# Block transposes on VectorE, one element at a time, and staged weight loads in a five-layer attention kernel

### What is the reference?

```python
# layer 3
q = layer_norm(query, gq, betaq); c = layer_norm(context, gkv, betakv)
Q = (q @ Wq + bq)...;  K = (c @ Wk + bk)...;  V = (c @ Wv + bv)...     # 16 heads of 16
attn = softmax(Q K^T / sqrt(16));  out = attn V, heads side by side
return query + out @ Wo + bo
# layer 4
q = query @ Wq + bq;  k = key_in @ Wk + bk;  v = key_in @ Wv + bv
scores = clip(ALPHA * (scores * mask) + (1 - ALPHA) * scores, -50, 50)
out = context @ Wo + bo
return layer_norm(query + out, gamma, beta)
```

### Which lines change?

In layers 3 and 4 `values` writes its columns in another arrangement. VectorE then transposes the 128 x 512 result from PSUM in 32 x 32 blocks (`blocks`), divides by the sums, and transposes the 128 x 256 result in blocks again into the operand of `o`. The steps `attended` and `zT` on TensorE and `values` and `zT` on ScalarE are gone for these two layers. The rows of the output weights and value biases are reordered on the host to fit. The value bias is multiplied by the output weights once, at the start, and added to the output bias (`bo`).

The orders of all engines and the string of banks are new: elements 4 to 7 come in one at a time, while others are still in earlier layers. The first attention's query and key weights become two loads. The later weight loads, the rotary tables and two thirds of the row constants are each issued only when the keys of given elements of layers 0 and 1 have been computed.

```diff
-WEIGHTS = [("qk0", 2 * 512), ("v0", 2 * 256), ("qk1", 2 * 512), ("v1", 2 * 256), ("fc1", 2 * 256), ("fc2", 2 * 256),
+WEIGHTS = [("q0", 2 * 256), ("k0", 2 * 256), ("v0", 2 * 256), ("qk1", 2 * 512), ("v1", 2 * 256), ("fc1", 2 * 256),
+           ("fc2", 2 * 256),
...
-LOADS = [("first", "qk0", "qk0"), ("v0", "v0", "v0"), ("second", "qk1", "fc2"), ("third", "q2", "kv2"),
-         ("last", "qk3", "o4"),
-         ("o2", "o2", "o2"), ("gate", "gate", "up"), ("down", "down", "down")]
+LOADS = [("q0", "q0", "q0"), ("k0", "k0", "k0"), ("v0", "v0", "v0"), ("second", "qk1", "fc2"), ("third", "q2", "kv2"),
+         ("o2", "o2", "o2"), ("gate", "gate", "up"), ("down", "down", "down"), ("fourth", "qk3", "o3"),
+         ("last", "qk4", "o4")]
...
+
+            def output_biases(b):
+
+                pe.wait_ge(sem("vb_wide"), 4)
+                ready("o3")
+                ready("o4")
+                ps = begin("bo", b)
+                for a in range(2):
+                    last = product(ps[:, a * D:(a + 1) * D], lambda c: vb_wide[:, a, c, :],
+                                   lambda c: W(f"o{3 + a}")[:, c, :], C)
+                end(last, "bo", b)
...
                 once(pe, sem("exp_done"), unit(a, b, U - 1) + 1)
                 slot = TURN_OF[a, b] % 2
                 ps = begin(f"v{a}", b)
+                pairs = ps.rearrange("p (c r e q) -> p c e r q", c=C, r=R, e=PAIR)
                 for u in range(U):
+                    cols = ps[:, u * S:(u + 1) * S] if a < 2 else pairs[:, u // PAIR, u % PAIR, :, :]
                     for k in range(HU):
-                        last = nc.tensor.matmul(ps[32 * k:32 * k + 32, u * S:(u + 1) * S],
-                                                v16[:, b % G, HU * u + k, :], probT[:, slot, u, k, :],
-                                                start=True, stop=True)
+                        last = nc.tensor.matmul(cols[32 * k:32 * k + 32], v16[:, b % G, HU * u + k, :],
+                                                probT[:, slot, u, k, :], start=True, stop=True)
                 end(last, f"v{a}", b)
...
-                    read_out(pe, f"zT{a}", b)
+                    pe.wait_ge(sem(f"turned{a}"), b + 1)
                     ps = begin(f"o{a}", b)
                     end(product(ps[:, 0:D], lambda c: actT[:, g, c, :], lambda c: W(f"o{a}")[:, c, :], C),
...
+            def by_blocks(a, b):
+
+                g = b % G
+                read_out(dve, f"v{a}", b)
+                read_out(dve, f"m{a}", b)
+                cells = flipped[:, g, :].rearrange("p (x w) -> p x w", w=VW)
+                link(nc.vector.reciprocal(rden[:, g, :], cells[:, :, 16]))
+                link(nc.vector.tensor_tensor(zn[:, g, :].rearrange("p (x d) -> p x d", d=16), cells[:, :, 0:16],
+                                             rden[:, g, :].unsqueeze(2).to_broadcast([P, H, 16]), ALU.mult))
+                nc.vector.transpose(actT[:, g, 0:2, :].rearrange("p c s -> p (c s)"), zn[:, g, :])\
+                    .then_inc(sem(f"turned{a}"), 1)
+
...
+                    once(dve, sem("su_vecs"), 16)
+                    for a in range(2):
+                        for c in range(C):
+                            nc.vector.tensor_copy(vb_wide[:, a, c, :], col(f"bv{3 + a}", c).to_broadcast([P, P]))\
+                                .then_inc(sem("vb_wide"), 1)
+                elif name == "bo":
+                    once(dve, row_sem("bo3"), 16)
+                    ps = take(dve, "bo", b)
+                    nc.vector.tensor_tensor(row("bo3"), ps[:, 0:D], row("bo3"), ALU.add).then_inc(sem("bo_ready"), 1)
+                    release(nc.vector.tensor_tensor(row("bo4"), ps[:, D:2 * D], row("bo4"), ALU.add), "bo", b)
+                    nc.vector.nop().then_inc(sem("bo_ready"), 1)
...
+                elif name == "blocks":
+                    ps = take(dve, f"v{a}", b)
+                    release(nc.vector.transpose(flipped[:, g, :], ps), f"v{a}", b)
+                elif name == "attended" and a > 2:
+                    by_blocks(a, b)
...
-                at, end = W_OFF["qk0"][0], sum(W_OFF["qk0"])
-                qk0, qk0_d = (t[:, at:end].rearrange("p (c n) -> p c n", c=C) for t in (w_sb, w_d))
-                sp.dma_start(qk0[:, :, 0:D], qk0_d[:, :, 0:D]).then_inc(sem("w_first"), 16)
+                fetch(*LOADS[0])
                 sp.dma_start(consts[:, 0:SMALL], consts_d[:, 0:SMALL]).then_inc(sem("su_small"), 16)
-                sp.dma_start(qk0[:, :, D:2 * D], qk0_d[:, :, D:2 * D]).then_inc(sem("w_first_keys"), 16)
                 fetch(*LOADS[1])
-                sp.dma_start(consts[:, SMALL:C_ALL], consts_d[:, SMALL:C_ALL]).then_inc(sem("su_cols"), 16)
+                fetch(*LOADS[2])
+                sp.dma_start(consts[:, SMALL:ROPE], consts_d[:, SMALL:ROPE]).then_inc(sem("su_cols"), 16)
                 sp.dma_start(actT[:, 1:G, 2:4, :].rearrange("p g c s -> p g (c s)"),
                              xT_d[1:G].rearrange("b p c s -> p b (c s)")).then_inc(sem("xT_first"), 16)
                 sp.dma_start(x_in[:, :, :], x_d[0:G].rearrange("b p x -> p b x")).then_inc(sem("x_in_first"), 16)
                 sp.dma_start(cols_sb[:, :], cols_d).then_inc(sem("su_vecs"), 16)
                 sp.dma_start(ctx[:, :, :], ctx_d[0:G].rearrange("b p x -> p b x")).then_inc(sem("ctx_first"), 16)
-                fetch(*LOADS[2])
-                sp.dma_start(rows_sb[:, :], rows_d).then_inc(sem("su_rows"), 16)
                 fetch(*LOADS[3])
+                sp.dma_start(rows_sb[:, 0:EARLY], rows_d[:, 0:EARLY]).then_inc(sem("rows_early"), 16)
+                sp.dma_start(mask3[:, :, :], mask3_d[0:G].rearrange("b o p x -> p (b o) x"))\
+                    .then_inc(sem("mask3_first"), 16)
+                keys_made(0, 2)
+                sp.dma_start(consts[:, ROPE:C_ALL], consts_d[:, ROPE:C_ALL]).then_inc(sem("su_rope"), 16)
+                sp.dma_start(rows_sb[:, EARLY:MIDDLE], rows_d[:, EARLY:MIDDLE]).then_inc(sem("rows_middle"), 16)
+                keys_made(0, 3)
+                fetch(*LOADS[4])
+                keys_made(1, 0)
                 sp.dma_start(mask1[:, :, :], mask1_d[0:G].rearrange("b o p x -> p (b o) x"))\
                     .then_inc(sem("mask1_first"), 16)
-                for load in LOADS[4:]:
-                    fetch(*load)
+                fetch(*LOADS[8])
+                fetch(*LOADS[9])
+                sp.dma_start(rows_sb[:, MIDDLE:R_ALL], rows_d[:, MIDDLE:R_ALL]).then_inc(sem("rows_late"), 16)
+                fetch(*LOADS[5])
+                keys_made(1, 1)
+                fetch(*LOADS[6])
+                keys_made(1, 2)
+                fetch(*LOADS[7])
                 sp.dma_start(ctxT[:, :, :, :].rearrange("p g c s -> p g (c s)"),
                              ctxT_d[0:G].rearrange("b p c s -> p b (c s)")).then_inc(sem("ctxT_first"), 16)
-                sp.dma_start(mask3[:, :, :], mask3_d[0:G].rearrange("b o p x -> p (b o) x"))\
-                    .then_inc(sem("mask3_first"), 16)
...
+def rows_by_block(w):
+
+    return w.reshape((C, PAIR, HU, D // H) + w.shape[1:]).swapaxes(1, 2).reshape(w.shape)
```

The order of TensorE where element 4 enters, first as it was, then as it is:

```diff
-        "tr.4.0.1 queries.4.0.0 attended.3.0.2 queries.4.0.1 lift.3.0.3 flip.3.0.3 shift.3.0.3 zT.3.0.2 keys.4.0.1 "
-        "o.3.0.2 nat.4.0.0 values.3.0.3 tr.4.0.2 keys.4.0.2 attended.3.0.3 queries.0.0.4 queries.4.0.2 nat.4.0.1 "
...
+        "tr.4.0.0 tr.3.0.1 out2.2.0.2 queries.4.0.0 queries.3.0.1 turn.2.2.2 turn.2.3.2 nat.4.0.0 x2T.1.0.3 "
+        "keys.3.0.1 h.1.0.3 queries.0.0.4 out2.2.1.2 nat.3.0.1 values.4.0.0 o2.2.0.2 flip.3.0.1 lift.3.0.1 keys.0.0.4 "
```

More of the change, by code:

```diff
@@ L76 @@
 SMALL = C_OFF["ident"][0]
+ROPE = C_OFF["cosq"][0]
+EARLY, MIDDLE = R_OFF["ln2g"][0], R_OFF["bo3"][0]
 ORDERS = {
@@ L273 @@
 BANKS = (
-    "0101212112020100012010010211221211211212033030200203223023221323212310312101302102103032023032232301"
-    "0310132321312323123222313102121021203030202323232010102100121033030313013013033012310100101320101230"
-    "2032232230120101020213003303301012233232112121313312310130130301131010330310132032031123121301201102"
-    "120012001010313123210120201321223231213010101323232321010221323323121312312213123132"
-)
-LOADS = [("first", "qk0", "qk0"), ("v0", "v0", "v0"), ("second", "qk1", "fc2"), ("third", "q2", "kv2"),
-         ("last", "qk3", "o4"),
-         ("o2", "o2", "o2"), ("gate", "gate", "up"), ("down", "down", "down")]
+    "0102112121212033003033010330303303030131030003123133123133132303123231132013231031030323232030203032"
+    "3220321230130132303212332312312322321303013020220231213121021032321311313223231232312132020303023223"
+    "2012313210301101001030130310010132323023203033020203023032023113022120232002311012102103230202323233"
+    "20202320020321212303010130102332010102112212112121122"
+)
+LOADS = [("q0", "q0", "q0"), ("k0", "k0", "k0"), ("v0", "v0", "v0"), ("second", "qk1", "fc2"), ("third", "q2", "kv2"),
+         ("o2", "o2", "o2"), ("gate", "gate", "up"), ("down", "down", "down"), ("fourth", "qk3", "o3"),
```

(38 more changed lines are left out.)

### Where does the old version spend its time?

The page is one execution under the profiler, slowest core; times in us unless marked ns, Lnnn a source line. Parts: engine busy times, 40 slices in busy tenths (PEclk is TensorE's granted clock), DMA queues, the critical chain, the costliest instruction groups (busy, mean ns, idle before and its releaser), DMA issues.

```text
span 535.0 us, 15270 instructions; the slowest of 8 cores (531.0 to 535.0 us)
## 1 busy us (share of the span) xinstructions
PE 500.4 (94%) x6280; PEld 419.7 (78%) x6280; DVE 324.4 (61%) x1066; ACT 300.6 (56%) x882; POOL 167.7 (31%) x330
## 2 busy tenths in 40 slices
PE   4978988999999999999999998999999999999974
PEld 3866776898697899888877777897988779988653
DVE  0665777999424334455887878784772622534875
ACT  1524555477767433568746664575757835347671
POOL 3322312678734001010004421774727401000001
PEclk9989999999999999999999999999999999999998
DMA  8996000010000000010001000000000000000000
GB/s 205 335 333 224 2 2 3 11 26 17 7 1 15 12 1 21 21 32 26 7 18 32 8 11 2 2 2 1 1 4 2 1 1 0 2 3 1 11 1 31
DMA packets 9990, 19.23 MB, mean 36 GB/s; under 512 B 960, under 2 KB 8768, under 8 KB 9024
## 3 DMA queue, kind: packets, MB, share of 16 engines
q1 hardware_dynamic: 9920, 18.25, 10.9%
HBM read 17.20 MB, written 1.05 MB: 34 GB/s over the span
## 4 chain that ended last, share of the span: by engine, by line
PE 62%; DVE 5%; ACT 4%; POOL 2%; issue 1%; ACTq 0%; DVEq 0%; POOLq 0%
PE gen_ps L525 39%; PE gen_ps L517 7%; PE scores_ps L643 3%; PE gen_ps L697 3%; PE scores_ps L621 3%; PE gen_ps L709 3%; PE scores_ps L617 2%; ACT wide L856 1%; POOL prob L1039 1%; ACT probT L831 1%; DVE probT L1150 1%; PE scores_ps L679 1%; ACT probT L834 1%; POOL wide L1025 1%; ACT wide L807 1%
## 5 line engine op out<-in xcount | busy, mean ns | idle before, releaser
L525 PE MATMUL gen_ps<-actT,w_sb 128*128 128x128 f32 x1344 | 171.8, 281 | 10.1 <-DMA w_sb<-weights_dram 7.5
L525 PEld LDWEIGHTS gen_ps<-actT,w_sb 128*128 128x128 f32 x1344 | 160.9, 194 | 18.0 <-issue 8.5
L957 POOL TENSOR_TENSOR rstd<-ve,consts 128x1 f32<-128x1 f32 x56 | 32.3, 579 | 174.1 <-DVE ve L1114 143.9
L1154 DVE TENSOR_REDUCE words<-scores_ps 128x4 f32<-128x512 f32 x96 | 60.5, 682 | 17.3 <-PE scores_ps L621 17.1
L831 ACT ACTIVATE probT<-scores_ps 128x512 f32<-128x512 f32 x96 | 50.8, 609 | 30.8 <-PE scores_ps L679 30.8
L525 PE MATMUL gen_ps<-w_sb,actT 128*128 128x256 f32 x224 | 59.2, 390 | 0.8 <-ACT actT L894 0.7
L525 PE MATMUL gen_ps<-w_sb,wide 128*128 128x256 f32 x256 | 58.1, 380 | 0.4 <-ACT wide L807 0.4
L1039 POOL TENSOR_SCALAR prob<-prob,rden 128x128 f32<-128x128 f32 x128 | 45.6, 376 | 34.7 <-DVE rden L1212 34.3
L525 PEld LDWEIGHTS gen_ps<-w_sb,wide 128*128 128x128 f32 x256 | 47.8, 190 | 6.6 <-ACT wide L807 0.5
L807 ACT ACTIVATE wide<-gen_ps 128x512 f32<-128x512 f32 x48 | 28.7, 597 | 39.5 <-PE gen_ps L697 29.1
L838 ACT ACTIVATE prob<-prob,negmax 128x128 f32<-128x128 f32 x128 | 49.5, 394 | 2.1 <-DVE negmax L1142 2.1
(11 more groups left out here) (122 smaller groups left out, 791.9 us busy)
## 6 DMA issues: line engine op xcount, KB each, us to landing
w_sb<-weights_dram SPq DMA_DIRECT2D x2, 2048.0 KB, 30.3
w_sb<-weights_dram SPq DMA_DIRECT2D x2, 1024.0 KB, 32.8
w_sb<-weights_dram SPq DMA_DIRECT2D x1, 1536.0 KB, 19.9
rows_sb<-rows_dram SPq DMA_DIRECT2D x1, 1408.0 KB, 16.6
w_sb<-weights_dram SPq DMA_DIRECT2D x1, 1280.0 KB, 13.0
out_dram<-res SPq DMA_DIRECT2D x8, 128.0 KB, 1.8
w_sb<-weights_dram SPq DMA_DIRECT2D x3, 256.0 KB, 5.4
actT<-xT_dram SPq DMA_DIRECT2D x5, 128.0 KB, 2.1
```

Of the source, the lines that this page charges most:

```text
L525: last = nc.tensor.matmul(ps, lhsT(c), rhs(c), start=(c == 0), stop=(c == chunks - 1))
L957: nc.gpsimd.tensor_tensor(dst, src, const("expo")[:, 0:width], ALU.pow)\
L1154: ins = nc.vector.tensor_reduce(top[:, u, :], ps, AX.X, ALU.max, negate=True)
```

### How long did it take before?

| | |
|---|---|
| median of 3 runs | 538.82 us (537.35 to 539.39) |
| the profiled execution's own time | 536.83 us |
| its span, slowest core | 535.0 us |
| TensorE (PE) busy | 500.4 us, 94% |
| VectorE (DVE) busy | 324.4 us, 61% |
| ScalarE (ACT) busy | 300.6 us, 56% |
| GpSimd (POOL) busy | 167.7 us, 31% |
| instructions | 15270 |

### Did it help?

The edit hardly moved the run time (-0.28%).

The changed kernel takes 536.77 us in the median (535.54 us at best), the kernel before 538.37 us in the same rounds. The ratio is 0.9972, with a 95% interval from 0.9958 to 0.9985: a gain of 0.3%, 1.5 us, where 20 us were forecast. One of its 13 runs took 581.0 us, with the cores of one half of the chip at a granted clock of 0.87 to 0.92; such runs stand in the medians given here, but in no ratio.

The account below looks back on a forecast made before the run. TensorE was taken to set the pace in the middle, between 107 and 481 us. Sum: 538.8 - 16.9 + 1.0 - 3 - 1.5 = 518.4, taken as 518 us, 8 times in 10 between 509 and 527.

Parts of the forecast that it names:

- The transposes taken out: Layers 3 and 4 and before the last projections, on TensorE: 10.2 and 6.7 us of transposes go, together 16.9 us.
- The bias product: Folded biases on TensorE, once: four products 256 columns wide, at twice 0.128 us each, add 1.0 us.
- Staged loads and one element at a time: First 80 us, TensorE idle for 14.3 us: smaller, staged loads and elements entering singly give back 2 to 4 us.
- The last chain: Last 40 us, TensorE idle for 11.5 us: two fewer crossings between engines shorten the chain, worth 1 to 2 us.
- That VectorE can carry the transposes: VectorE, 16 attentions: at most 1.4 us each, 22 us in all, carried by an engine busy 324 of 535 us.
- the new order find TensorE something to do in the middle: Between 107 and 481 us: work taken off TensorE saves time nearly one for one if the order keeps it occupied.
- the strongest adverse case: Five layers interleaved: late hand-overs and weights idle TensorE over 20 us more, clock falls, 543 us; slower by over 0.5%: 0.03.

### Why was the prediction wrong?

**The main cause.** The change brings in a small product early in TensorE's fixed order, value biases times output weights, and at the same time holds those weights back until the first keys of layer 1 are made. TensorE stands still before it, for 5.25 to 6.00 us on four of the eight cores, and its clock falls to half. With the five waits between the loads taken out (the ungated loads below) the kernel took 529.4 us instead of 536.8; with only the output weights issued earlier it took 530.5 us. This turned a gain of 1.7% into one of 0.3%. It is the largest cause that a run isolates, but 7.3 of the 18.4 us between the forecast of 518.4 and the result: without it the kernel would still be 11 us above the forecast.

**The transposes taken out: right.** 16.9 us of TensorE's busy time were forecast to go, 16.7 us went.

**The bias product: mis-sized, and its wait left out.** It was taken as 1.0 us; it takes 1.97 us at full clock, since its four float32 products are eight instructions in the trace and the share used was that of one instruction. The wait ahead of it was not in the sum at all, though the change had both halves: the product's step right after the scores of layer 1's first element, and the weights' load behind a wait for that element's keys.

**Staged loads and one element at a time were to give back 2 to 4 us at the start: wrong in sign.** TensorE's idle time in the first 80 us rose from 14.3 to 19.8 us. With ungated loads it was 15.2 us (64.77 us busy), still not below the 14.3 of before.

**The last chain was to get shorter, worth 1 to 2 us: wrong in sign.** From 480 us on TensorE was idle for 11.5 us before and 15.6 us after. With ungated loads it was 15.8 us there (31.44 of 47.2 us busy), at a clock of 0.82 instead of 0.95. Only two elements' layers 3 and 4 are left at the end, and VectorE's softmax steps and transposes alternate with short products. Two crossings fewer in the chain did not make up for that.

**That VectorE can carry the transposes was read from its busy share of 61%: right in the new order, but not for that reason.** With the same 18.5 us of transposes set into the old order of steps, the kernel took 563.3 us, 25 us more than before, because VectorE's fixed queue came late to the transpose that frees the PSUM bank. With ScalarE emptying the bank it took 547.4 us. VectorE carries them in the new order, in which TensorE waits for it for 5 us instead of 31. The rewritten order and banks, with ungated loads, are worth 34 us beside the block transposes (563.3 against 529.4). The forecast asked only that the new order find TensorE something to do in the middle, and there it was right: TensorE's idle time between 100 and 440 us fell from 6.8 to 2.6 us.

**The sum, from the slowest cores.** The work taken off is 16.7 - 2.0 = 14.7 us. The measured change of TensorE's busy time is -6.3 us, so 8.4 us came back as longer instructions; the mean granted clock fell from 0.989 to 0.969 of full speed, which over 535 us would be 10.7 us if TensorE never stood idle. Idle time adds 6.4 us. -14.7 + 8.4 + 6.4 = 0.1 us, as the spans have it (535.0 and 535.1). For the same three terms the forecast had -15.9, nothing, and -4.5 us: 1.2 us of the miss are work, 8.4 us longer instructions and 10.9 us idle time. With ungated loads the same sum is -14.7 + 5.7 + 1.2 = -7.8 us (491.4 us busy, 35.8 idle, span 527.2). So 2.7 us of slower instructions and 5.2 us of idle time are the staged loads', and 5.7 and 1.2 us remain.

The 1.2 us of idle time are mostly 4.4 us less between 100 and 440 us and 4.3 us more from 480 us on. Of the 5.7 us, the last values, scores and output products, at half clock, make 2.5 us: they took 3.3 us more than at full clock (1.94 + 1.79 + 1.93 + 2.08 against 1.08 + 1.15 + 1.08 + 1.13), but the kernel before had one slow product there too, its last values at 1.87 us. The rest isn't itemized. Extra products that kept the clock up shortened the tail by 0.7 to 1.6 us on most cores and left the kernel at 530.3 us, so what the tail's clock costs the kernel stays open.

The two rates seen, 1.97 against 3.75 us for the same product, are the clock's two levels, 2.4 and 1.2 GHz. The Trainium skill, "TensorE: Matmul & The Clock Gate", section "What's actually happening", says that the slow rate is the default and that activity releases it. The traces agree as far as they go: the clock was 0.50 to 0.72 around and after the waits of 5 to 6 us, and it stayed at 1.00 in the tail when products filled the waits. The length of the last wait alone does not tell, though: the clock was 1.00 after one of 2.4 us, but with ungated loads one core's 32 score products took 1.87 us instead of 1.11 after a wait of 1.62 us.

Of the strongest adverse case that was named, late hand-overs in VectorE's longer queue, late weights and a falling clock, the late weights and the clock are what the traces show, at 6 us more of idle time instead of the 20 it was given. The late hand-overs are not: TensorE's waits for VectorE grew from 3.2 to 5.0 us only.

### What carries over to other kernels?

When loads are held back behind steps of the kernel, go through the fixed order of the engine that uses them and look for the first step that needs each one: here a 2 us product in a place where nothing could pass it cost 6 to 7 us, and in the traced execution the four cores that it hit hardest ended 6 to 9 us after their neighbours. Work moved to an engine with spare time also moves the release of a PSUM bank into that engine's queue; ask what stands ahead of it there, not how busy the engine is. And work taken off the pacing engine can come back in part where the engine then waits: here, even with ungated loads, 5.7 of 14.7 us did, 2.5 of them as products at half clock.

### What was not expected of the hardware?

- Two neighbouring cores that loaded at nearly the same time did not get on evenly at first: core 1 issued 1.2 us after core 0, moved 78 against 369 GB/s from 46 to 50 us, and began the product 4.7 us later. In every pair the core that issued second got its weights 12.5 to 13.2 us after its issue, the first 8.7 to 9.9 us after. In all 12 runs that the comparison uses, the slowest core was above 533 us while another was below 529 us.
- VectorE's float32 transpose in blocks takes 0.71 us for 128 x 512 out of PSUM and 0.70 us out of SBUF (in the kernel in which ScalarE copied the bank first), and 0.445 us for 128 x 256: 18.5 us for 16 attentions, against an estimate of at most 22.
